# An inverse modulus by GpSimd's power, a copy by ScalarE, and three reorderings in a vision block on eight cores

## The diff under test

Five things. GpSimd raises the squared modulus (128x96) to the power -1, where VectorE took a reciprocal. ScalarE copies the coefficients to PSUM, where VectorE did. The last subtraction of the imaginary products goes from GpSimd to VectorE, and VectorE splits the first two weight pieces after the token statistics. Piece 6 of the weights is split by VectorE between the two images' row maxima of the first group, and TensorE waits for weight rows one at a time. In the tail, the second tile is picked and sent to its experts before the third is routed, and GpSimd makes the shares of the second tile and scales the third.

```diff
-            pool.tensor_tensor(b[0], b[4], b[5], ALU.add).then_inc(norm_in, 1)
+            own(pool.tensor_tensor(b[0], b[4], b[5], ALU.add))
...
-            pool.wait_ge(a_inverse, 1)
+            own(pool.tensor_tensor(b[1], b[0], minus_one[:, :].broadcast_to([P, CH]), ALU.pow))
             pool.tensor_tensor(b[2], b[3], b[1], ALU.mult).then_inc(b_over_a, 1)
...
-            dve.wait_ge(norm_in, 1)
-            dve.reciprocal(bw[:, 1, :], bw[:, 0, :]).then_inc(a_inverse, 1)
...
 # ScalarE
-            for n in range(3):
+            for n in range(2):
                 sine_values(n)
+            act.wait_ge(xc_made, 1)
+            act.activation(xc_psum..., xc..., ACT.Copy).then_inc(xc_copied, 1)
+            sine_values(2)
...
 # GpSimd, ssm_sub(n)
+                if n == NSUB - 1:
+                    pool.tensor_tensor(to, x_of(1, n, xc), a_of(cosine, n), ALU.mult).then_inc(last_im_parts, 1)
+                    return
...
 # VectorE
                 if n == 0:
-                    dve.wait_ge(decays, NSUB)
-                    own(dve.tensor_copy(xc_psum[:, :, :, :], xc[:, :, :, :]))
                     norm(0)
+                    dve.wait_ge(xc_copied, 1)
                 if n == 1:
                     scale(0)
                 products(n)
-            for n in range(2):
-                low_weights(n)
+            last_im = cp_im[:, (NSUB - 1) % CP_SLOTS]
+            dve.wait_ge(last_im_parts, 1)
+            dve.tensor_tensor(last_im, last_im, cp_u[:, :, :], ALU.subtract).then_inc(im_made, 1)
...
             norm(1)
+            low_weights(0)
             for task in TASKS[0:2]:
                 low_part(task)
+            low_weights(1)
             low_weights(2)
...
                 mask_max(g, 0)
+                if g == 0:
+                    low_weights(6)
                 mask_max(g, 1)
...
 # TensorE
-                    pe.wait_ge(w_split, row_end(g + 1))
                     for j in range(QPG + 1):
+                        pe.wait_ge(w_split, row_end(g) + j + 1)
                         project(("A", g + 1, j), row_end(g) + j, slice(0, PT))
...
-            keep_busy(3)
             turn_weights(1)
+            keep_busy(2)
+            experts(1)
+            keep_busy(1)
             turn_weights(2)
-            experts(1)
+            keep_busy(1)
             experts(2)
...
 # VectorE, tail
             route(1)
+            pick(1)
+            invert(1)
             route(2)
-            pick(1)
             pick(2)
-            share()
-            add_last_share()
+            invert(2)
+            share_last()
             finish(1)
             finish_last()
...
 # GpSimd, tail
+            share_of(1).then_inc(second_share, 1)
             pool.wait_ge(scaled, 1)
             pool.tensor_tensor(z[:, 0, :], z[:, 0, :], h2[:, 0, :], ALU.add).then_inc(first_made, 1)
+            pool.wait_ge(last_share, 1)
+            scale_and_shift(TT - 1).then_inc(last_added, 1)
...
 # ScalarE, tail
+            router_exps(1)
             scale_first_experts()
-            router_exps(1)
+            copy_weights(1)
             router_exps(2)
-            copy_weights(1)
             copy_weights(2)
             scale_second_experts()
```

More of the change, by code:

```diff
@@ L217, in vit_tower @@
         ev = sb("ev", [P, 5, CH], c=one)
+        minus_one = sb("minus_one", [P, 1], c=one)
         pw = sb("pw", [P, 15, CH], c=one)
@@ L252, in vit_tower @@
             sem(s) for s in ("re_pieces", "turn_pieces", "rates_turned", "turned_copied"))
-        norm_in, a_inverse, b_over_a, half_made, xc_made = (
-            sem(s) for s in ("norm_in", "a_inverse", "b_over_a", "half_made", "xc_made"))
+        b_over_a, half_made, xc_made, xc_copied = (sem(s) for s in ("b_over_a", "half_made", "xc_made", "xc_copied"))
         exponents, decays, phases, sines = (sem(s) for s in ("exponents", "decays", "phases", "sines"))
@@ L257, in vit_tower @@
         cp_used, s_made = sem("cp_used"), sem("s_made")
+        last_im_parts = sem("last_im_parts")
         gram_full, rows_squared, squares_full, norms, bounds, scales = (
@@ L267, in vit_tower @@
             sem(s) for s in ("h_turned", "hT_ready", "lg_full", "top_ready", "rest_ready", "all_exp"))
-        inverted, first_made = sem("inverted"), sem("first_made")
-        picked, shares, scaled, last_added, wt_full, wt_ready, eb_full, out_made = (
-            sem(s) for s in ("picked", "shares", "scaled", "last_added", "wt_full", "wt_ready", "eb_full", "out_made"))
+        inverted, first_made, second_share, last_share = (
+            sem(s) for s in ("inverted", "first_made", "second_share", "last_share"))
+        picked, scaled, last_added, wt_full, wt_ready, eb_full, out_made = (
+            sem(s) for s in ("picked", "scaled", "last_added", "wt_full", "wt_ready", "eb_full", "out_made"))
         block = ctx.enter_context(nc.Block())
@@ L366, in pieces @@
             return o_pieces(part, task[2]), OUT_EVAC
-        SPLIT_AFTER = {("V", 0): ("rows", 5), ("V", 1): ("rows", 6), ("T", 0, 3): ("rows", 7), ("V", 2): ("rows", 8),
+        SPLIT_AFTER = {("V", 0): ("rows", 5), ("T", 0, 3): ("rows", 7), ("V", 2): ("rows", 8),
                        ("A", 2, 1): ("rows", 9), ("A", 2, 2): ("rows", 10), ("A", 3, 1): ("output", 4), ("A", 3, 2): ("output", 5)}
@@ L827, in _ @@
                 decay_values(n)
-            for n in range(3):
+            for n in range(2):
                 sine_values(n)
+            act.wait_ge(xc_made, 1)
+            act.activation(xc_psum[:, :, :, :].rearrange("p r c i -> p (r c i)"), xc[:, :, :, :].rearrange("p r c i -> p (r c i)"),
+                           ACT.Copy).then_inc(xc_copied, 1)
+            sine_values(2)
             square_second_rows()
@@ L852, in high_parts @@
                         high_weights(n) if kind == "rows" else high_output_weights(n)
+                    if task == ("V", 1):
+                        high_weights(6)
                     for n in ACT_SQUARES_AFTER.get(task, ()):
@@ L892, in scale_second_experts @@
                 act.wait_ge(eb_full, 2)
-                act.wait_ge(shares, 1)
+                act.wait_ge(second_share, 1)
                 act.activation(acc[1][:, :], acc[1][:, :], ACT.Identity, scale=small[:, 3, 1:2],
@@ L950, in _ @@
             b = [bw[:, i, :] for i in range(8)]
+            pool.memset(minus_one[:, :], -1.0)
             own(pool.memset(rates[:, :, :, :], 0.0))
@@ L979, in _, with share_of, scale_and_shift @@
                 root(1, f_var, f_rstd, j)
[L980 to L985, removed]
+            def share_of(j):
+                s = [small[:, i, j:j + 1] for i in range(8)]
+                pool.wait_ge(picked, j + 1)
+                pool.wait_ge(inverted, j + 1)
+                own(pool.tensor_tensor(s[5], s[4], s[3], ALU.mult))
+                own(pool.tensor_tensor(s[5], s[5], rstd[:, 1, 1, j:j + 1], ALU.mult))
+                pool.tensor_scalar(s[6], s[5], 1.0, None, ALU.add, ALU.bypass)
+                return pool.tensor_scalar(s[7], mv[:, 1, j, 0:1], s[5], -1.0, ALU.mult, ALU.mult)
+            def scale_and_shift(j):
+                return pool.tensor_scalar(h2[:, j, :], h2[:, j, :], small[:, 6, j:j + 1], small[:, 7, j:j + 1], ALU.mult, ALU.add)
+            own(share_of(0))
             root(1, f_var, f_rstd, TT - 1)
-            own(pool.tensor_scalar(h2[:, 0, :], h2[:, 0, :], small[:, 6, 0:1], small[:, 7, 0:1], ALU.mult, ALU.add))
+            own(scale_and_shift(0))
+            share_of(1).then_inc(second_share, 1)
             pool.wait_ge(scaled, 1)
             pool.tensor_tensor(z[:, 0, :], z[:, 0, :], h2[:, 0, :], ALU.add).then_inc(first_made, 1)
+            pool.wait_ge(last_share, 1)
+            scale_and_shift(TT - 1).then_inc(last_added, 1)
         @block.vector
@@ L1286, in pick, with invert, share_last @@
                                          op0=ALU.is_lt, op1=ALU.mult, accum_out=small[:, 4, j:j + 1]).then_inc(picked, 1)
-            def share():
-                s = [small[:, i, 1:TT] for i in range(8)]
-                dve.reciprocal(s[3], s[1])
+            def invert(j):
+                dve.reciprocal(small[:, 3, j:j + 1], small[:, 1, j:j + 1]).then_inc(inverted, 1)
+            def share_last():
+                s = [small[:, i, TT - 1:TT] for i in range(8)]
+                dve.wait_ge(inverted, TT)
                 dve.wait_ge(picked, TT)
-                tt(s[4], s[4], rstd[:, 1, 1, 1:TT], ALU.mult)
-                tt(s[5], s[4], s[3], ALU.mult)
+                stt(s[5], s[4], s[3], rstd[:, 1, 1, TT - 1:TT], ALU.mult, ALU.mult)
                 dve.tensor_scalar(s[6], s[5], 1.0, None, ALU.add, ALU.bypass)
[L1296 to L1303, removed]
+                dve.scalar_tensor_tensor(out=s[7], in0=mv[:, 1, TT - 1, 0:1], scalar=-1.0, in1=s[5],
+                                         op0=ALU.mult, op1=ALU.mult).then_inc(last_share, 1)
             def finish_last():
@@ L1316, in finish @@
                 dve.wait_ge(scaled, j + 1)
```

(3 more changed lines are left out.)

## What the kernel has to compute

```python
dt = jnp.exp(log_dt)
A = -jnp.exp(inv_A_real) + 1j * A_imag
C = (B * C) * (jnp.exp(A * dt[:, None]) - 1.0) / A          # x is C; (16, 192, 64)
V = jnp.exp((A * dt[:, None])[:, :, None] * ell)            # ell = 0..511
h = 2.0 * jnp.einsum('chn,hnl->chl', C, V).real             # (16, 192, 512)

qkv = layernorm(h) @ weight_qkv.T                           # 16 heads, 4 kv heads, D = 128, taken as one sequence per image
attn = softmax(causal(q @ k.T / sqrt(128)))
h = h + (attn @ v) @ weight_proj.T

flat = layernorm(h)
scores = softmax(flat @ router_weight.T + router_bias)      # 64 experts
topk_w, topk_idx = top_k(scores, 8)
h = h + flat * topk_w.sum(-1, keepdims=True) + einsum(topk_w, expert_bias[topk_idx])
```

## Where the time went without the edit

| | before |
|---|---|
| time, median of 3 runs (lowest to highest) | 185.73 us (185.32 to 185.84) |
| the profiled execution's own time | 182.93 us |
| its span on the slowest of 8 cores | 180.9 us (179.9 to 180.9 over the cores) |
| TensorE matmul busy | 154.1 us, 85% |
| VectorE (DVE) busy | 136.4 us, 75% |
| ScalarE (ACT) busy | 114.7 us, 63% |
| GpSimd (POOL) busy | 55.1 us, 30% |
| chain of waits that ended last, by engine | PE 49%, DVE 29%, ACT 7%, issue 6%, POOL 5%, DMA 2% |

### Profiler output for the unedited kernel

One profiled execution on the slowest core, in us unless ns is written; L12 is line 12 of the kernel. 1 busy time (PEld: TensorE's weight loads), 2 busy tenths in 40 slices (PEclk: granted clock), 3 DMA queues, 4 the chain that ended last, 5 costly groups with the idle time before them and its releaser, 6 DMA issues.

```text
span 180.9 us, 3650 instructions; the slowest of 8 cores (179.9 to 180.9 us)
## 1 busy us (share of the span) xinstructions
PE 154.1 (85%) x1358; PEld 100.6 (56%) x1358; DVE 136.4 (75%) x389; ACT 114.7 (63%) x260; POOL 55.1 (30%) x72
## 2 busy tenths in 40 slices
PE   0068649975989998999999999999999999999980
PEld 0025447765978658656366546476555554546750
DVE  1999999999989767899899495476837292736853
ACT  3069895997952178799777965289906396711450
POOL 2530289999620100095000710003500007102340
PEclk9999955897899999999999999999999999999995
DMA  5999991124422699300000000000000000000013
GB/s 98 299 331 323 328 290 44 39 53 95 72 52 53 192 301 317 127 0 0 0 4 0 0 4 0 0 2 5 0 0 0 0 4 0 0 0 0 4 58 116
DMA packets 9569, 14.50 MB, mean 80 GB/s; under 512 B 6928, under 2 KB 7440, under 8 KB 8528
## 3 DMA queue, kind: packets, MB, share of 16 engines
q1 hardware_dynamic: 9296, 14.01, 26.4%
q10 hardware_dynamic: 256, 0.26, 0.5%
HBM read 12.70 MB, written 1.57 MB: 79 GB/s over the span
## 4 chain that ended last, share of the span: by engine, by line
PE 49%; DVE 29%; ACT 7%; issue 6%; POOL 5%; DMA 2%; DVEq 1%
PE four L540 14%; PE four L606 13%; PE four L523 7%; ACT P L864 5%; DVE w_arena L1076 3%; DVE phase L1013 2%; PE four L594 2%; POOL P L942 2%; DVE four L1024 2%; PE four L599 2%; POOL P L944 2%; DVE cp_re L1001 2%; PE four L598 2%; DVE cp_re L1027 2%; PE four L571 2%
## 5 line engine op out<-in xcount | busy, mean ns | idle before, releaser
L540 PE MATMUL four<-xT,w_arena 128*128 128x384 f16 (+2 forms) x300 | 40.1, 294 | 0.3 <-DVE xT L1091 0.3
L540 PEld LDWEIGHTS four<-xT,w_arena 128*128 128x128 f16 x300 | 26.9, 98 | 12.6 <-DVE xT L1091 0.4
L606 PE MATMUL four<-wp_arena,oT 128*128 128x512 f16 x144 | 32.4, 379 | 0.0
L942 POOL TENSOR_TENSOR P<-P,rec 128x512 f32<-128x512 f32 x8 | 9.2, 1150 | 73.6 <-DVE rec L1120 73.6
L864 ACT ACTIVATE P<-P,nmx,alpha 128x128 f32<-128x128 f32 (+1 forms) x48 | 23.8, 498 | 3.7 <-DVE nmx L1116 3.5
L606 PEld LDWEIGHTS four<-wp_arena,oT 128*128 128x128 f16 x144 | 14.0, 98 | 15.8
L462 PE MATMUL four<-cosine,cp_re 64*64 64x64 f32 x192 | 15.7, 262 | 3.4 <-POOL cp_im L932 3.4
L1076 DVE SCALAR_TENSOR_TENSOR w_arena<-w_arena,w_scale 128x1024 f16<-128x1024 f32 (+2 forms) x11 | 16.2, 1477 | 1.8 <-ACT w_arena L776 1.6
L462 PEld LDWEIGHTS four<-cosine,cp_re 64*64 64x64 f32 x192 | 13.8, 165 | 5.2 <-issue 2.5
L1091 DVE SCALAR_TENSOR_TENSOR PT<-four,PT 128x512 f16<-128x512 f32 (+1 forms) x16 | 8.9, 616 | 8.6 <-ACT PT L806 8.6
L464 PE MATMUL four<-phase,cp_im 64*64 64x64 f32 x192 | 15.4, 257 | 0.0
(11 more groups left out here) (180 smaller groups left out, 309.4 us busy)
## 6 DMA issues: line engine op xcount, KB each, us to landing
wp_arena<-in_wp SPq DMA_DIRECT2D x4, 1024.0 KB, 11.5
w_arena<-in_wq SPq DMA_DIRECT2D x3, 1280.0 KB, 21.0
w_arena<-in_wq SPq DMA_DIRECT2D x1, 2304.0 KB, 13.8
ssm_out<-S SPq DMA_DIRECT2D x10, 64.0 KB, 1.8
H<-ssm_out SPq DMA_DIRECT2D x4, 128.0 KB, 3.5
out<-z SPq DMA_DIRECT2D x2, 256.0 KB, 2.0
tab<-in_phase_constants SPq DMA_DIRECT2D x1, 384.0 KB, 6.4
par<-in_par SPq DMA_DIRECT2D x1, 336.0 KB, 5.0
```

What stands on the lines that cost most here:

```text
L540: mm = pe.matmul(b[:, 0:cols.stop - cols.start], w_parts[:, row, l, k, :], xT[:, r, k, cols], start=(l + r + k == 0), stop=(r == 1 and k = ...
L606: mm = pe.matmul(acc[j][:, :], oT[:, l, h, j * P:(j + 1) * P], wp[:, g * QPG + h, r, :], start=(g == 0 and h == 0 and c == 0), stop=(g == ...
L942: pool.tensor_tensor(P0[:, b2], P0[:, b2], rec[:, b2, 0:QPG].unsqueeze(2).broadcast_to([P, QPG, S0]), ALU.mult)
```

## Expected

VectorE's small operations, then GpSimd's products bound the front, TensorE the middle, a chain through the router the end. Gains of 0.3 + 0.8 = 1.1 us of 185.73 us gave 184.6 us, range 183.3 to 187.0 us.

## Measured

Run time went up by 5.2%.

| | before | changed |
|---|---|---|
| time, median (lowest to highest) of 4 runs | 185.76 us (185.32 to 185.84) | 192.14 us (191.71 to 194.31) |
| the profiled execution's own time | 182.93 us | 192.19 us |
| its span on the slowest core | 180.9 us | 190.1 us |
| GpSimd busy | 55.1 us | 70.2 us |
| VectorE busy | 136.4 us | 134.4 us |

The ratio is 1.052, with a 95% interval of 1.043 to 1.061. It compares undisturbed executions only, and the four timed here of the kernel before took over 2 us longer than its profiled one, so that the two medians (192.14 / 185.76 = 1.034) differ by less.

What follows compares the result with a forecast made beforehand.

Steps and rivals of the forecast that it cites:

- the 5.4 us in which nothing waits for it: Before the tokens: GpSimd, free from about 9.9 us, has some 5.4 us for the power before VectorE's product at 16.80 us.
- the low end: GpSimd's power before the tokens: 96 columns cost about 0.8 us if 0.4 us are paid once, so it fits.
- The rival: GpSimd's power pays per column: coefficients up to 34 us late, kernel up to 219 us; slower given 0.25.
- The tail's 0.8 us: Tail: with the second tile's experts ahead of the third's, VectorE's 1.00 us wait for ScalarE's scaling ends about 0.8 us sooner.
- 0.3 us up to the first turned probabilities: From the start to the first turned probabilities: a gain of 0.3 us in all.
- 0.7 us sooner by GpSimd's rounds: Before the tokens: without VectorE's reciprocal and coefficient copy, GpSimd's rounds of products start about 0.7 us sooner.
- 0.5 us kept of the weight pieces: Two weight pieces split after the tokens: TensorE starts projections 1 us sooner but keeps only some 0.5 us.
- 0.4 us taken back by the piece between the row maxima: First scores: the moved 1.82 us piece delays the reciprocals GpSimd's normalisation waits for, taking back about 0.4 us.
- 1 us was forecast: After the tokens: with two weight pieces moved behind them, TensorE starts the projections 1 us sooner.

## Review

### Why the prediction was wrong

The forecast was a gain of 1.1 us, to 184.6 us; the kernel took 192.14 us. One step carries the miss: that GpSimd's power over 96 columns fits into the 5.4 us in which nothing waits for it.

- **The main cause is the power's length.** It took 15.74 us. On the slowest core VectorE waited 11.81 us for what follows it, and the coefficients came 10.1 us later than before. From the coefficients to the first residual sum the changed kernel then took 0.2 us less than the kernel before (141.64 against 141.87 us), and from there to the last output 0.8 us less: 10.1 - 0.2 - 0.8 = 9.1 us of the 9.2 us between the two spans (190.1 and 180.9 us). With VectorE's reciprocal (0.74 us) put back and all else left as changed, the wait is gone and the kernel takes 184.66 us; with the power alone put into the kernel before, it takes 195.22 us against 185.64 (the lowest executions 192.33 and 182.30 us). The loss goes with the power in both directions.
- **How the step went wrong.** The only row on a power was one of a single column, 592 ns, against 189 ns for a product of one column. From one width, a fixed price and a price per column can't be told apart. The forecast set the bounds at 0.8 and 39 us and then chose the low end without a number for it. Three widths now give the line: 0.584 us for 1 column, 8.05 for 48, 15.74 for 96, so (8.05 - 0.58) / 47 = 0.159 and (15.74 - 8.05) / 48 = 0.160 us for each further column. To fit 5.4 us, the power could have had some 30 columns. The 5.4 us were about right on some cores and too long on others: a power for which VectorE would not have waited could have lasted 5.5 us on the core with the shortest wait (15.67 - 10.15) and 3.9 us on the slowest (15.74 - 11.81). The Trainium skill's GPSIMD Engine Reference says in Instruction dispatch (section 2.1) that GpSimd works through a `tensor_tensor` in an ordinary loop of its software; the straight line through three widths agrees.
- **The other side was named, with about the right price.** The rival said that a price per column makes the coefficients up to 34 us late, and that a quarter of the highest price gives about 189 us. The measured price is 0.4 of the highest (15.7 of 39 us). By the rival's own sum that gives 184.6 + 15.7 - 5.4 = 194.9 us, 2.8 us more than the 192.14 us measured, because the forecast started from 185.73 us; from the 182.93 us of the profiled execution the same sum gives 192.1. It was the likelihoods that were wrong: a price known only to within a factor of 50 is no ground for a range that leaves out one end.
- **The tail's 0.8 us was right.** From the first residual sum to the last output the tail went from 15.87 to 15.09 us. VectorE's operation on ScalarE's scaled tile starts 13.56 us after the first residual sum, where it started at 14.33 us, and its wait for that tile fell from 1.00 to 0.55 us.
- **The middle came out near the forecast in size, but not by its steps.** The forecast counted 0.3 us up to the first turned probabilities; the steps that it named (0.7 us sooner by GpSimd's rounds, 0.5 us kept of the weight pieces, 0.4 us taken back by the piece between the row maxima) add up to 0.8, so the closeness is partly luck. With the reciprocal back, on seven of the eight cores, the projections start 32.2 to 33.2 us after the coefficients, against 34.0 us on all eight before: 0.9 to 1.8 us sooner, where 1 us was forecast. The first turned probabilities come 1.2 to 1.7 us sooner (61.2 to 61.6 against 62.9 us). TensorE then waits 1.22 us instead of 0.20 for GpSimd's last normalisation, so that up to the second group's scores 0.2 to 0.7 us remain, 0.5 on the median core. ScalarE's copy of the coefficients, the subtraction given to VectorE and the weight pieces were changed together, and no run parts them. The 0.4 us that the piece between the row maxima was to take back did not show: with that piece put back as well, the median core takes 71.28 us from the coefficients to the second group's scores, against 71.24. With the reciprocal back, the middle one of the eight cores ends at 179.2 to 179.6 us in its four executions, some 0.8 us sooner than in most of those of the kernel before.

### What to carry to other kernels

Before an operation goes to another engine, find its price at the width it will have; a row of one column fixes neither the fixed part nor the part per column, and a second width does. Moving 0.74 us from a busy engine to an idle one is a loss as soon as the idle engine's result is waited for: write down when the result is wanted and how long the new operation may last, and where the bounds of its price straddle that, let the range hold both. In a bundle of changes, take the one with the unknown price out first; the rest may be good.

### What the runs showed of the hardware

- GpSimd's power costs 0.16 us for each column of 128 partitions, whether VectorE works beside it or stands still: VectorE worked through about 4.9 us of both, of the 8.05 us for 48 columns and of the 15.74 us for 96, and the price per column is the same. That is 21 times VectorE's reciprocal of the same tile (0.74 us), while a product of 128x96 takes GpSimd 0.39 us and VectorE about 0.26. The Trainium skill's GPSIMD Engine Reference, in its opening, puts VectorE at roughly twice GpSimd's speed in ordinary elementwise arithmetic; the products here agree in size (1.5 times), and the power is far outside it.
- In the kernel before, VectorE's two 128x1024 weight pieces and GpSimd's last subtraction overlapped, and each time the one that started second was the longer. The first piece (from 45.79 us) took its usual 1.28 us. The subtraction, started beside it at 46.06 us, took 2.15 us instead of 1.27, and the second piece, started beside the subtraction at 46.99 us, took 2.30 us instead of 1.28. After the change the piece runs alone in 1.28 us.
- A core can lose over 3 us where TensorE's clock is at the lower of its two levels. With the reciprocal back, core 1's tokens came about 1.5 us later than core 3's, its TensorE waited 2.16 us for them, and its 60 projections after that took 8.14 us from the first to the last, at a granted clock of 0.50 from 52 to 56 us; core 3, at 1.00, took 7.05 us for them. The engine has two levels, 1.2 and 2.4 GHz, and 0.50 is the lower. Core 1 had its second group's scores 74.9 us after the coefficients, the others after 71.0 to 71.5 us, and it set the span of that execution (182.6 us against 179). With the power alone in the kernel before, three cores show the same: 8.7 to 9.0 us for the projections instead of 6.71, and 75.0 instead of 71.7 us to the second group's scores. One of them, core 0, had a granted clock of 0.50 from 64 to 68 us, core 2 of 1.00, although both had waited the same 1.36 us for the first tokens. What decides between them is not shown.
